# A fused Mamba and mixture-of-LoRA kernel: one input product a tile later, and two silu calls in the other order

## The diff under test

Chunk 0's input product moves from tiles 10 and 11 to tiles 11 and 12 on TensorE, and with it ScalarE's four copies of it (three taps and the sum's start) from tile 11 to tile 12. At tile 28 ScalarE does the silu of the old sequence's z first, and only then waits for the tap sums and does the silu of the new xc.

```diff
-    X_IN, Z_IN = ((10, 13, 16, 20), (49, 52, 56, 58))
+    X_IN, Z_IN = ((11, 13, 16, 20), (49, 52, 56, 58))
...
             if q == SILU:
+                if begun(s):
+                    gate_silu(s - 1, 1 - par)
                 act.wait_ge(conv_step, (TAPS - 1) * DC * (s + 1))
                 nc.scalar.activation(xc[:, par], xc[:, par], ACT.Silu).then_inc(xc_ready, 1)
-                if begun(s):
-                    gate_silu(s - 1, 1 - par)
                 nc.scalar.preload_act_table_set("natural_log_exp_and_others")
```

## The program it belongs to

```python
# 16 sequences of 512 positions, 256 features; d_inner 512, 16 states
xz = layernorm(x) @ W_in.T
xc, z = split(xz)                                  # 512 channels each
xc = silu(causal_conv4(xc, conv_w) + conv_b)
dBC = xc @ W_x.T                                   # delta (64), B (16), C (16)
delta = softplus(dBC[:64] @ W_dt.T + b_dt)
h[t] = exp(delta * A) * h[t-1] + delta * B * xc    # for each of 16 states
y = sum_n C_n * h_n + Dp * xc
out = (y * silu(z)) @ W_out.T
x = x + layernorm(out)
# then a feed-forward block with eight LoRA experts, top 2, on the same rows
```

## The kernel as it stood

| what | value |
|---|---|
| median of 3 runs | 3057.08 us (3055.82 to 3057.71) |
| the profiled execution | 3058.17 us, span 3056.1 us |
| TensorE matmul busy | 2826.9 us (92%) |
| VectorE busy | 2590.1 us (85%) |
| ScalarE busy | 2015.9 us (66%) |
| GpSimd busy | 1932.7 us (63%) |
| scans on VectorE (L715) | 1024, 1218.2 us busy, mean 1206 ns |
| silu of xc (L462) | 15, each 1910 to 1917 ns, 107.1 us apart in the stretch below |

### Profiler output for the unedited kernel

The page is one execution under the profiler, slowest core; times in us unless marked ns, Lnnn a source line. Parts: engine busy times, 40 slices in busy tenths (PEclk is TensorE's granted clock), DMA queues, the critical chain, the costliest instruction groups (busy, mean ns, idle before and its releaser), DMA issues.

```text
span 3056.1 us, 51029 instructions
## 1 busy us (share of the span) xinstructions
PE 2826.9 (92%) x16776; PEld 2258.5 (74%) x16776; DVE 2590.1 (85%) x3648; ACT 2015.9 (66%) x3298; POOL 1932.7 (63%) x2049
## 2 busy tenths in 40 slices
PE   8898898889889888988988799999999999999997
PEld 5677677667766776776777678888888888888886
DVE  7999999999999999999999977777777777777764
ACT  7887888788788888878886644444444444444443
POOL 3778877878877787888778444444444444444444
PEclk9999999999999999999999899999999999999998
DMA  1423433343343334234324320000000000000000
GB/s 47 83 61 72 90 65 68 77 84 69 70 91 65 68 77 84 68 72 91 67 58 94 71 83 15 22 22 21 21 21 22 21 21 22 21 21 22 15 15 21
DMA packets 67151, 160.28 MB, mean 52 GB/s; under 512 B 4112, under 2 KB 53520, under 8 KB 54224
## 3 DMA queue, kind: packets, MB, share of 16 engines
q0 software_dynamic: 13680, 99.62, 16.5%
q1 hardware_dynamic: 53216, 57.41, 5.8%
HBM read 40.62 MB, written 16.78 MB: 19 GB/s over the span
## 4 chain that ended last, share of the span: by engine, by line
PE 38%; DVE 8%; issue 2%; ACT 2%; POOL 1%; DMA 0%; DVEq 0%; POOLq 0%; ACTq 0%
PE bx_ps L1751 19%; PE ht_ps L1751 5%; PE side L1755 5%; PE bx_ps L1755 5%; DVE h L715 1%; PE ht_ps L808 1%; DVE f_rw L1590 1%; PE bx_ps L808 1%; DVE f_a_parts L1709 1%; DVE y_acc L701 1%; DVE f_a L1703 1%; PE side L803 1%; ACT f_a_parts L1479 1%; DVE f_select L1601 1%; DVE f_top_sum L1586 1%
## 5 line engine op out<-in xcount | busy, mean ns | idle before, releaser
L715 DVE TENSOR_TENSOR_SCAN h<-da,bx_ps 128x512 f32<-128x512 f32 x1024 | 1218.2, 1206 | 73.8 <-PE ht_ps L808 34.7
L383 POOL TENSOR_SCALAR v<-u_t,bc 128x512 f32<-128x512 f32 x1024 | 715.9, 803 | 130.2 <-PE bx_ps L808 90.3
L808 PE MATMUL ht_ps<-ident,h 128*128 128x128 f32 x4096 | 631.9, 277 | 148.7 <-DVE y_acc L701 100.0
L1361 POOL TENSOR_TENSOR f_aw<-f_a,f_rw_all 128x512 f32<-128x512 f32 x256 | 336.0, 1313 | 669.3 <-DVE f_a L1703 388.9
L532 ACT ACTIVATE da<-delta,a_neg 128x512 f32<-128x512 f32 x1024 | 700.1, 719 | 5.2 <-DVE h L715 5.1
L808 PEld LDWEIGHTS bx_ps<-ident,v 128*128 128x128 f32 x4096 | 491.7, 142 | 239.0 <-issue 171.6
L808 PE MATMUL bx_ps<-ident,v 128*128 128x128 f32 x4096 | 623.4, 275 | 24.3 <-POOL v L383 24.3
L808 PEld LDWEIGHTS ht_ps<-ident,h 128*128 128x128 f32 x4096 | 462.5, 142 | 214.1 <-DVE h L715 153.6
L1709 DVE TENSOR_TENSOR f_a_parts<-f_a,f_a_parts 128x512 fp32r<-128x512 f32 x256 | 246.2, 962 | 221.0 <-ACT f_a_parts L1479 220.9
L701 DVE SCALAR_TENSOR_TENSOR y_acc<-ht_ps,bc,y_acc 128x512 f32<-128x512 f32 x512 | 370.8, 725 | 0.9 <-PE ht_ps L808 0.9
L550 ACT ACTIVATE part<-ht_ps,bc 128x512 f32<-128x512 f32 x384 | 263.1, 685 | 118.2 <-PE ht_ps L808 116.8
(11 more groups left out here) (218 smaller groups left out, 4518.9 us busy)
## 6 DMA issues: line engine op xcount, KB each, us to landing
part_sum<-part POOLq DMA_DIRECT2D x95, 1024.0 KB, 7.3
xs<-in_x SPq DMA_DIRECT2D x16, 512.0 KB, 8.2
xr<-in_x SPq DMA_DIRECT2D x16, 512.0 KB, 3.8
x_between<-xr SPq DMA_DIRECT2D x16, 512.0 KB, 2.9
f_xg<-x_between SPq DMA_DIRECT2D x16, 512.0 KB, 3.9
f_xr<-x_between SPq DMA_DIRECT2D x16, 512.0 KB, 4.9
out<-f_o SPq DMA_DIRECT2D x16, 512.0 KB, 2.9
w_in<-in_w_in SPq DMA_DIRECT2D x1, 1024.0 KB, 6.1
```

The lines of the kernel that those rows point to most:

```text
L383: nc.gpsimd.tensor_scalar(v[:, n % 2, j], u_t[:, par, j], bc[:, par, j, n:n + 1], 1.0, ALU.mult, ALU.mult).then_inc(v_ready, 1)
L715: nc.vector.tensor_tensor_scan(h[:, n % 2, i], da[:, n % 2, i], bx_ps[i][:, :], 0.0, ALU.mult, ALU.add).then_inc(scan_done, 1)
L808: last = nc.tensor.transpose(out[:, i * P:(i + 1) * P], b, ident[:, :])
L1361: nc.gpsimd.tensor_tensor(aw[:, k], a[:, k], rw_all[par][:, k], ALU.mult).then_inc(aw_step, 1)
```

## Expected

VectorE's scans, 1.2 us on each of 64 pieces a sequence, set the pace. Gains of 1.45 and 0.3 us, together 1.75 us in 14 sequences, give 24 us off 3057: 3033 us, range 3022 to 3048.

## Timing with the edit

Faster: a run takes 1.4% less time than it did.

The kernel after takes 3014.31 us (median of 4 runs, 3011.23 to 3015.04) against 3056.99 us for the one before in the same comparison: 42.7 us less, ratio 0.9859, 95% interval 0.9842 to 0.9876.

A forecast was written before the change was run, and what follows sets the result against it.

The forecast's parts named there:

- First place: Tiles 10 to 16: VectorE gaps of 0.64, 0.85 and 0.37 us shrink to 0.4 us, taking 1.45 us a sequence.
- two mechanisms: TensorE: product waits about 0.4 us for y1 sum, its half takes 0.87; copies before scaled piece cost 0.92 us bank wait.
- Second place: Tile 28 silu swap: silu of z fills ScalarE's 1.53 us wait; following 0.57 us gap mostly closes, counted 0.3 us.
- The moment of ScalarE's return: After the silus at tile 28, ScalarE is free 1.5 us earlier for the scaled pieces.
- The number of sequences: Gain of 1.75 us counted in the 14 sequences with both an old and a new neighbour, 24 us.
- The strongest way to the other side: Tile 28: early tap sums, silu of z delays new xc 1.9 us, VectorE 0.9 us late; 3070 us; slower chance 0.04.

## Afterwards

### Why the direction was right and the gain was sized at about half

**The main cause.** VectorE's scans, 64 to a sequence and one to a tile, set the pace, and the change shortens the time between them in two separate places by taking away idle time in front of them: by 1.56 us in tiles 10 to 16 and by 1.34 us in tiles 28 to 40 of each of the 14 middle sequences. The idle time in front of the scans fell from 73.8 to 33.7 us. Each part was run by itself: with the input product and its copies a tile later alone the kernel took 3035.33 us, with the silu of z ahead of that of xc alone 3035.87 us, against 3056.13 us before and 3014.31 us with both.

**First place: sized right.** The forecast took 1.45 us a sequence from tiles 10 to 16, from three gaps of 0.64, 0.85 and 0.37 us. They became 0.23 and 0.18 us, which is 1.45 us of idle time. The time between the tiles shrank by 1.56 us, 0.1 us more; the overlap told in the last section would account for a gap that is gone altogether.

The forecast named two mechanisms here, and the runs bear out both. Before, the product stood at tile 10 of TensorE's queue, waited for the last y1 sum, and everything behind it came late; then ScalarE's copies of the product held up a scaled piece, ScalarE's multiplication of a transposed result, whose `ht_ps` bank TensorE needed free. With the copies alone put behind the scaled piece the kernel took 3049.85 us: only the 0.37 us gap closed. What the wait of the product and what its first half each cost was not separated: no run keeps one without the other. With the product alone put later and the copies left ahead of the scaled piece it took 3061.59 us, slower than before, since ScalarE then stood in front of the scaled piece until the later product had ended, and TensorE waited 1.79 us for the bank. The Trainium skill, in "PSUM — Partial Sum Buffer", section "Engine vs sequencer instructions", says that the queues of ScalarE, VectorE and GpSimd are strictly first in, first out. The trace agrees: that scaled piece had its data at 809.75 us and started at 813.73, right behind the copies and one decay.

**Second place: the term that was mis-sized.** The forecast saw that the silu of z would fill ScalarE's 1.53 us of waiting for the last tap sum and that the gap of 0.57 us at tile 32 would mostly close, and it counted 0.3 us a sequence. It measured 1.34 us, four times as much: 18.8 us instead of 4.2 us over 14 sequences. That 14.6 us is most of the 18.7 us by which the forecast missed the median; 2.0 us of the first sequence, which it left out, and the 0.11 us a sequence of the first place (1.5 us) are nearly all the rest.

The step that failed was to follow ScalarE's lateness to one gap only, and to count half of that one without a reason. The moment of ScalarE's return was forecast well: 1.5 us earlier, and its first decay behind the silus started 3.14 us after the scan of tile 28 before and 1.53 us after, 1.6 us earlier. What was missing is how many gaps hang on it: in 10 of the 14 sequences VectorE stood for 0.57 to 0.59 us at tile 32 and for another 0.52 or 0.53 us at tile 37, and over all 14 the idle time in tiles 28 to 40 fell from 1.21 to 0.08 us a sequence. The timeline of ScalarE before, behind the silus, shows it coming back to the scaled piece of tile 24 at 838.06 us and then working without a pause:

```profile
836.14 1.28 ACT L465 ACT_TABLE_LOAD   x1
837.44 0.72 ACT L532 ACTIVATE da<-delta,a_neg 128x512 f32<-128x512 f32 x1
838.06 0.67 ACT L550 ACTIVATE part<-ht_ps,bc 128x512 f32<-128x512 f32 x1
```

TensorE's timeline before has two waits that hang on it, for that piece's bank (838.06 + 0.67 = 838.73 us) and for the copy of `dt_raw`:

```profile
838.88 0.63 PE L808 MATMUL ht_ps<-ident,h 128*128 128x128 f32 x4 [0.63 <-DVE h L715]
...
846.86 1.12 PE L803 MATMUL side<-dt_raw,w_dt 64*128 64x512 f32 x2 [0.15 <-ACT dt_raw L471]
```

The first of them names VectorE's scan, but the last scan that this transpose needs, that of tile 27, had ended at 832.23 + 1.21 = 833.44 us; what ended just before 838.88 us and holds its bank was ScalarE's piece. And VectorE before pays at several tiles, not only at 841.28 us:

```profile
844.15 1.22 DVE L715 TENSOR_TENSOR_SCAN h<-da,bx_ps 128x512 f32<-128x512 f32 x1 [0.16 <-PE ht_ps L808]
...
848.71 1.22 DVE L715 TENSOR_TENSOR_SCAN h<-da,bx_ps 128x512 f32<-128x512 f32 x1 [0.26 <-ACT da L532]
```

In most other sequences one gap of 0.52 us at tile 37 stands in place of these two. After, all are gone in 12 of the 14 sequences; one keeps 0.25 us at tile 37 where it had 0.87, and one keeps 0.86 us in three gaps where it had 2.06 us in four. The sums over all waits say the same of the decays: VectorE's wait for `da` of ScalarE was 12.0 us before and 2.5 us after. These rows are the kernel before and then the kernel after, in total, times and longest us:

```profile
DVE h L715 <- ACT da L532: 12.0, 26, 2.0
```

```profile
DVE h L715 <- ACT da L532: 2.5, 4, 2.0
```

With the product moved but the old silu order it was 13.6 us. That it is the moment of ScalarE's return that counts was tried directly: in the kernel before, the silu of z cut to 64 columns left the hand-over of xc alone and gave the same 1.34 us in tiles 28 to 40 (3033.93 us). In the kernel after the same cut left tiles 28 to 40 as they were (3012.01 us, its interval against before overlapping that of after), so a shorter silu of z brings nothing more.

**The number of sequences.** The forecast counted 14, those with an old and a new neighbour. The swap needs only a new one, so the first sequence gains 1.3 us by it too, and 0.7 us by the moved product and copies: 2.0 us. The last sequence, where neither part has anything to do, was 1.7 us shorter than in the one profiled execution of before, and 2.1 to 3.1 us shorter in the traces of the six partial changes, the slower one among them. The trace of before has a wait of 1.42 us at its tile 24, where none of the other seven traces has more than 0.36 us. Only one execution of the kernel before was traced, so whether this 1.7 us belongs to the kernel or to that execution stays open.

**The strongest way to the other side** was that the tap sums come early and the silu of z then delays new xc by its full 1.9 us, for 3070 us. The last tap sum ends at 811.32 us after, when ScalarE is just finishing the silu of z (809.61 to 811.53 us). New xc is ready 0.22 us after the scan of tile 28 starts, against 0.03 us before, and TensorE's first product of it starts 2.46 us after that scan in both kernels (means over the 14 sequences). So the 0.2 us of delay reach nobody, as forecast.

### What to carry to other kernels

In an engine's queue, work that must wait anyway (a silu behind tap sums) is where independent work of the same length goes for free; work on which another engine's bank hangs goes ahead of it. When an engine falls behind, its lateness is to be followed through all gaps until it has caught up, since the first gap is only part of it; bringing the engine back earlier than its consumers need is worth nothing more. Moving a product later on one engine asks for its consumers on the next engine to be moved as well: here the product alone lost 5.5 us, the copies alone won 6.3 us, and both together won 20.8 us.

### What the runs showed of the hardware

A gap costs a little more than its idle time. VectorE's instructions overlap when nothing is waited for, while one that waits starts only after the one before has ended. In the rows of before a y1 sum starts at 801.31 us and takes 0.72, which is until 802.03, and the next scan starts at 801.95, 0.08 us sooner:

```profile
801.95 1.21 DVE L715 TENSOR_TENSOR_SCAN h<-da,bx_ps 128x512 f32<-128x512 f32 x1
```

From tile 10 to the end of a sequence the number of VectorE's gaps above 0.05 us fell from 8.6 to 5.8. By an estimate from these two numbers that is 2.8 x 0.08 = 0.2 us a sequence beyond the 2.6 us of idle time that the same count gives (4.50 to 1.92 us), 2.8 us together, where the tiles give 1.56 + 1.34 = 2.9 us.

A change of ScalarE's function table cost its 1283 ns and nothing more that can be seen: the load at 836.14 us ends at 837.42, and the decay behind it starts at 837.44. The Trainium skill, in "ScalarE activation tables: per-element evaluation and per-set limits", section "What a function is on this engine", puts two functions of different sets one table load of 1283 ns apart; the trace agrees, with 1283 ns for each of the loads at tile 28.
